# A long convolution in a fused four-layer kernel: nine of sixteen heads convolved during combine and norm, stored by ScalarE and multiplied on GpSimd

## The edit

Nine heads (`STORED`) are convolved before the normed rows are complete: six ahead of the turning of the first four batches, three between the two halves of it. ScalarE copies their PSUM banks to SBUF (`store_y`), GpSimd multiplies them there by q in place (`times_q`), and VectorE only sums them over i (`sum_stored`). The other seven heads go through `weigh` as before, on four pairs of banks. Every head's Toeplitz matrix has a place of its own, ten of them are loaded right after the context rows, before the end of the expert stage, and six after the results. GpSimd makes the pairs of heads 0 and 1 within the expert stage; the pairs of the others have six buffers. The loops over heads are unrolled.

```diff
 HC = 16
 CW = 8
 LC = 2 * P
-TB = 4
+EARLY_T = 10
+KVB = 6
+STORED = 9
...
         ctx_l = cT[:, :, :].rearrange("p c (b n) -> p c b n", b=B)
-        kv = [wall[:, at1 + 2048 + 1024 * i: at1 + 3072 + 1024 * i].rearrange("p (c n) -> p c n", c=2)
-              for i in range(2)]
-        toep = [wall[:, at1 + 4096 + 256 * i: at1 + 4352 + 256 * i] for i in range(TB)]
+        kv = ([hT[:, i, :].rearrange("p (c n) -> p c n", c=2) for i in range(2)]
+              + [wall[:, at1 + 1024 * i: at1 + 1024 * (i + 1)].rearrange("p (c n) -> p c n", c=2)
+                 for i in list(range(4)) + [8, 9]])
         prod = [wall[:, at1 + 5120 + 512 * i: at1 + 5632 + 512 * i] for i in range(2)]
...
+        at_y = at1 + 2176
+        y_conv = [wall[:, at_y + 1024 * i: at_y + 1024 * (i + 1)].rearrange("p (c n) -> p c n", c=2)
+                  for i in range(STORED)]
+        v_flat = [v_all[:, :, :, :, :].rearrange("p b s g d -> p (b s g d)"),
+                  v_buf[:, :, :, :, :].rearrange("p b s g d -> p (b s g d)")]
+        toep = ([v_flat[0][:, 256 * i:256 * (i + 1)] for i in range(4)]
+                + [v_flat[1][:, 256 * i:256 * (i + 1)] for i in range(6)]
+                + [wall[:, at_t + 256 * i: at_t + 256 * (i + 1)] for i in range(4)]
+                + [wall[:, at_y + 1024 * STORED + 256 * i: at_y + 1024 * STORED + 256 * (i + 1)] for i in range(2)])
...
+        def toep_sem(h):
+            return (0, EARLY_T) if h < EARLY_T else (1 + (h - EARLY_T) // 2, 2)
...
+            def toep_load(h):
+
+                src = bass.AP(tensor=kc.tensor, offset=h * (P - 1 + LC), ap=[[1, P], [1, LC]])
+                sp.dma_start(toep[h], src).then_inc(toep_in[toep_sem(h)[0]], 16)
+
+            for h in range(EARLY_T):
+                toep_load(h)
             sp.wait_ge(M[0]["w2_done"], MOE[0]["tiles"])
-
-            def toep_load(h, p, first=False):
-
-                if not first:
-                    sp.wait_ge(S["conv_done"], 2 * h - 6)
-                src = bass.AP(tensor=kc.tensor, offset=h * (P - 1 + LC), ap=[[1, P], [1, LC]])
-                sp.dma_start(toep[p], src).then_inc(toep_in[p], 16)
-
-            for h in range(TB):
-                toep_load(h, h, True)
             results_in(sp, 0)
+            for h in range(EARLY_T, HC):
+                toep_load(h)
             sp.dma_start(moe_w[1], a["w_moe1"]).then_inc(S["lay1_in"], 16)
             sp.dma_start(sgu, a["sgu"]).then_inc(S["lay1_in"], 16)
             sp.dma_start(sdn, a["sdn"]).then_inc(S["lay1_in"], 16)
-            with sp.Fori(1, HC // TB) as i:
-                for k in range(TB):
-                    toep_load(TB * i + k, k)
             rows_out(sp, 3)
...
+        def product(pool, h, c):
+
+            if h >= 2 + KVB:
+                pool.wait_ge(S["conv_done"], 2 * (h - KVB) + 2)
+            k = ctx_l[:, c, :, CW * h:CW * (h + 1)]
+            pool.tensor_tensor(kv[kv_of(h)][:, c, :].rearrange("p (b i j) -> p b i j", b=B, i=CW),
+                               k.unsqueeze(3).to_broadcast([P, B, CW, CW]),
+                               k.unsqueeze(2).to_broadcast([P, B, CW, CW]),
+                               ALU.mult).then_inc(S["kv_done"], 1)
+
+        def kv_of(h):
+            return h if h < 2 else 2 + (h - 2) % KVB
+
+        BANK = {h: (1, 0, 2)[h % 3] for h in range(STORED)}
+        for i, h in enumerate(range(STORED, HC)):
+            BANK[h] = (3, 1, 0, 2)[i % 4]
+        BEFORE = {h: max(g for g in range(h) if BANK[g] == BANK[h])
+                  for h in range(HC) if any(BANK[g] == BANK[h] for g in range(h))}
+
+        def bank_of(h):
+            return BANK[h]
+
+        def pow_rstd(pool, n, part=None):
 
             for i, (norm, lo, hi) in enumerate(NORM_PARTS):
-                if norm == n:
+                if norm == n and (part is None or (lo > 0) == part):
...
@@ -448,6 +481,10 @@
                 for t in range(XB):
                     gather(t)
                 for t in range(n):
+                    if t == 6:
+                        pool.wait_ge(S["ctxl_in"], 16)
+                    if 6 <= t < 10:
+                        product(pool, (t - 6) // 2, t % 2)
                     if t + XB < n:
                         gather(t + XB)
                     scatter(t)
@@ -485,28 +522,35 @@
-            pool.wait_ge(S["ctxl_in"], 16)
             pool.wait_ge(M[0]["w2_done"], MOE[0]["tiles"])
-
-            def products(h, p, first=False):
-                if not first:
-                    pool.wait_ge(S["conv_done"], 2 * (h - 1))
-                cols = slice(CW * h, CW * h + CW) if isinstance(h, int) else bass.ds(h * CW, CW)
+            for h in range(2, 8):
                 for c in range(2):
-                    k = ctx_l[:, c, :, cols]
-                    pool.tensor_tensor(kv[p][:, c, :].rearrange("p (b i j) -> p b i j", b=B, i=CW),
-                                       k.unsqueeze(3).to_broadcast([P, B, CW, CW]),
-                                       k.unsqueeze(2).to_broadcast([P, B, CW, CW]),
-                                       ALU.mult).then_inc(S["kv_done"], 1)
-
-            products(0, 0, True)
-            products(1, 1, True)
-            products(2, 0)
-            pow_rstd(pool, 2)
-            with pool.Fori(1, HC // 2 - 1) as i:
-                products(2 * i + 1, 1)
-                products(2 * i + 2, 0)
-            products(HC - 1, 1)
+                    product(pool, h, c)
+            pow_rstd(pool, 2, 0)
+            for h in range(8, 10):
+                for c in range(2):
+                    product(pool, h, c)
+            pow_rstd(pool, 2, 1)
+            for h in range(10, 14):
+                for c in range(2):
+                    product(pool, h, c)
+
+            def times_q(h):
+
+                if h == 0:
+                    pool.wait_ge(S["tr_copied"], 3 * B)
+                pool.wait_ge(S["y_stored"], 2 * h + 2)
+                q = hT[:, :, :].rearrange("p c (b n) -> p c b n", b=B)[:, :, :, CW * h:CW * (h + 1)]
+                for c in range(2):
+                    y = y_conv[h][:, c, :].rearrange("p (b j i) -> p b j i", b=B, j=CW)
+                    pool.tensor_tensor(y, y, q[:, c].unsqueeze(2).to_broadcast([P, B, CW, CW]), ALU.mult
+                                       ).then_inc(S["y_times_q"], 1)
+
+            for h in range(STORED):
+                times_q(h)
+                if h < HC - 14:
+                    for c in range(2):
+                        product(pool, 14 + h, c)
             pow_rstd(pool, 3)
             moe_pool(pool, 1)
...
-            def weigh(h, k):
-
-                cols = slice(CW * h, CW * h + CW) if isinstance(h, int) else bass.ds(h * CW, CW)
+            def weigh(h, turn):
+
+                cols = slice(CW * h, CW * h + CW)
                 pv = [prod[c].rearrange("p (b j i) -> p b j i", b=B, j=CW) for c in range(2)]
+                k = bank_of(h)
                 for c in range(2):
                     dve.wait_ge(S["conv_done"], 2 * h + c + 1)
-                    if not (isinstance(h, int) and h == 0):
-                        dve.wait_ge(S["convT_done"], 2 * h - 1 + c)
+                    if turn:
+                        dve.wait_ge(S["conv_read"], 2 * turn - 1 + c)
                     q = hT[:, c, :].rearrange("p (b n) -> p b n", b=B)[:, :, cols]
                     y = bk(2 * k + c).rearrange("p (b i j) -> p b j i", b=B, i=CW)
                     dve.tensor_tensor(pv[c], y, q.unsqueeze(2).to_broadcast([P, B, CW, CW]), ALU.mult
                                       ).then_inc(S["conv_used"], 1)
                 for c in range(2):
-                    dve.wait_ge(S["conv_used"], 2 * h + c + 1)
-                    dve.tensor_reduce(convT[:, c, :, cols], pv[c], AX.X, ALU.add).then_inc(S["convT_done"], 1)
+                    dve.wait_ge(S["conv_used"], 2 * turn + c + 1)
+                    dve.tensor_reduce(convT[:, c, :, cols], pv[c], AX.X, ALU.add).then_inc(S["conv_read"], 1)
+
+            def sum_stored(h):
+
+                for c in range(2):
+                    dve.wait_ge(S["y_times_q"], 2 * h + c + 1)
+                    dve.tensor_reduce(convT[:, c, :, CW * h:CW * (h + 1)],
+                                      y_conv[h][:, c, :].rearrange("p (b j i) -> p b j i", b=B, j=CW),
+                                      AX.X, ALU.add).then_inc(S["convT_done"], 1)
 
             dve.wait_ge(S["tr_copied"], 3 * B)
-            for h in range(TB):
-                weigh(h, h)
-            with dve.Fori(1, HC // TB) as i:
-                for k in range(TB):
-                    weigh(TB * i + k, k)
+            done = 0
+            for turn, h in enumerate(range(STORED, HC)):
+                weigh(h, turn)
+                for _ in range(2 if turn < 2 else 1):
+                    sum_stored(done)
+                    done += 1
+            assert done == STORED
...
-            copy_rows(act, 2)
+
+            def store_y(h):
+
+                k = bank_of(h)
```

(69 more changed lines are left out.)

## The program it belongs to

```python
def _L1_xattn_ref(k, v, q, ssm_kernel, D, head_dim):     # k = v = ctx_2048, q = layernorm(x)
    B, HD, L = k.shape                                    # 8, 128, 256
    H = HD // head_dim                                    # 16 heads of 8 rows
    fft_size = 2 * L
    k_ = k.reshape(B, H, head_dim, L)
    v_ = v.reshape(B, H, head_dim, L)
    q_ = q.reshape(B, H, head_dim, L)
    kv = jnp.einsum('bhil,bhjl->bijhl', k_, v_)
    y = irfft(rfft(kv, n=fft_size) * rfft(ssm_kernel, n=fft_size), n=fft_size)[..., :L]
    out = y + kv * D[None, None, None, :, None]
    out = jnp.einsum('bijhl,bhil->bjhl', out, q_)
    return out.reshape(B, H * head_dim, L)

x = x + _L0_xattn_ref(_layernorm(x), ctx_2048, ...)
x = x + _L0_ffn_ref(_layernorm(x), ...)
x = x + _L1_xattn_ref(ctx_2048, ctx_2048, _layernorm(x), ssm_kernel, D, 8)
x = x + _L1_ffn_ref(_layernorm(x), ...)
```

## The kernel as it stood

| | |
|---|---|
| time, median of 3 runs | 560.38 us (558.84 to 562.96) |
| the profiled execution | 566.62 us, span 564.8 us |
| busy over the span | PE 80%, VectorE 45%, ScalarE 31%, GpSimd 29% |
| 345 to 376 us (combine, norm, turning) | PE 16.82, VectorE 16.83, ScalarE 3.69, GpSimd 14.71 us busy; PE clock 0.77 |
| 376 to 414 us (convolution) | PE 35.24, VectorE 37.82, ScalarE 0.14, GpSimd 22.38 us busy; PE clock 0.96 |
| 414 to 440 us (adding back, norm, routing) | PE 21.84, VectorE 14.98, ScalarE 6.82, GpSimd 2.01 us busy; PE clock 0.61 |

### Profiler output for the unedited kernel

How to read it: one execution, slowest core, us unless ns; L and a number is a source line. 1 busy time by engine, 2 the same in 40 slices (tenths; PEclk the granted TensorE clock), 3 DMA queues, 4 the chain that set the end, 5 groups by cost and what they waited for, 6 DMA issues and landing times.

```text
span 564.8 us, 8299 instructions
## 1 busy us (share of the span) xinstructions
PE 450.5 (80%) x2522; PEld 301.7 (53%) x2523; DVE 253.0 (45%) x705; ACT 173.5 (31%) x341; POOL 162.3 (29%) x163
## 2 busy tenths in 40 slices
PE   4992485988998751999999997659969798999970
PEld 1471152544554440899999995224437575555540
DVE  2293561666664348111111110789984711222224
ACT  0220052666666610333333331010003113344420
POOL 1100000000000102266666655248700076223330
PEclk9995586999999975699999999859975989999995
DMA  9939788458300198122222222953111034111116
GB/s 288 191 61 137 124 315 219 66 84 224 55 15 2 38 371 350 41 66 76 65 74 73 66 66 76 387 222 51 32 37 39 0 106 99 44 41 46 44 49 223
DMA packets 42481, 64.45 MB, mean 114 GB/s; under 512 B 24731, under 2 KB 35387, under 8 KB 41019
## 3 DMA queue, kind: packets, MB, share of 16 engines
q1 hardware_dynamic: 33670, 49.35, 31.1%
q0 software_dynamic: 5184, 14.16, 8.6%
q10 hardware_dynamic: 3600, 0.59, 0.6%
HBM read 50.50 MB, written 13.39 MB: 113 GB/s over the span
## 4 chain that ended last, share of the span: by engine, by line
PE 64%; DVE 12%; DMA 9%; issue 6%; ACT 3%; SPq 2%; ACTq 1%; POOL 1%; DVEq 0%; POOLq 0%
PE st_ps L1225 13%; PE bank L1196 11%; PE bank L1376 6%; PE bank L1201 5%; PE st_ps L1260 4%; DMA wall<-msplit 3%; PE st_ps L1360 3%; DVE mx L798 2%; PE bank L1281 2%; PE st_ps L1177 2%; PE bank L1296 2%; DMA parts<-results 2%; ACT wall L1038 2%; PE bank L1212 2%; DMA wall<-q_parts_by_row 1%
## 5 line engine op out<-in xcount | busy, mean ns | idle before, releaser
L1225 PE MATMUL st_ps<-wall,parts 128*128 (+1 forms) x340 | 86.8, 387 | 0.7 <-DVE parts L704 0.7
L443 POOL DMA_INDIRECT results<-parts,dst_row x54 | 52.8, 978 | 92.3 <-ACT parts L991 92.3
L1225 PEld LDWEIGHTS st_ps<-wall,parts 128*128 128x128 f32 (+1 forms) x340 | 58.8, 191 | 13.5 <-issue 8.6
L1196 PEld LDWEIGHTS bank<-parts,h_sb 128*128 128x128 f32 x496 | 63.4, 201 | 3.3 <-ACT parts L972 1.8
L1196 PE MATMUL bank<-parts,h_sb 128*128 128x128 f32 x496 | 64.1, 285 | 1.0 <-ACT parts L972 1.0
L683 DVE COPY h_sb<-wall 128x1024 f32 x31 | 21.5, 694 | 92.3 <-PE bank L1196 91.2
L798 DVE TENSOR_REDUCE mx<-bank 128x2 f32<-128x448 f32 x64 | 38.1, 620 | 43.9 <-PE bank L1334 43.5
L1360 PE MATMUL st_ps<-wall 118*128 118x256 bf16 x256 | 44.7, 281 | 16.4 <-DMA wall<-msplit 14.5
L437 POOL DMA_INDIRECT parts<-rows,src_row x31 | 42.9, 1385 | 27.6 <-DVE src_row L668 18.5
L477 POOL COPY v_buf<-v_all 128x128 f32 (+1 forms) x8 | 2.3, 290 | 144.4 <-PE bank L1376 116.5
L925 ACT ACTIVATE hT<-st_ps 128x256 f32<-128x256 f32 x32 | 11.7, 383 | 102.2 <-PE st_ps L1100 102.0
(11 more groups left out here) (172 smaller groups left out, 729.3 us busy)
## 6 DMA issues: line engine op xcount, KB each, us to landing
wall<-in_w_moe SPq DMA_DIRECT2D x3, 4096.0 KB, 16.0
wall<-in_w_moe SPq DMA_DIRECT2D x1, 4864.0 KB, 17.1
wall<-in_w_moe SPq DMA_DIRECT2D x2, 2048.0 KB, 7.4
parts<-results SPq DMA_DIRECT2D x16, 256.0 KB, 5.0
wall<-k_parts_by_row SPq DMA_DIRECT2D x8, 384.0 KB
rows<-h_sb SPq DMA_DIRECT2D x8, 256.0 KB, 5.1
wall<-kernels_with_d SPq DMA_DIRECT2D x16, 128.0 KB, 3.2
wall<-in_q_rows SPq DMA_DIRECT2D x3, 512.0 KB
```

Source lines behind the costliest of these rows:

```text
L443: pool.indirect_dma_start(yd[:, :], bass.IndirectOffsetOnAxis(dst_row[:, t:t + 1], 0), y_sb[p], None).then_inc(m["stored"][p], 16)
L1196: ins = pe.matmul(bk(p)[:, P * i:P * (i + 1)], w1_now[p][:, w0:w0 + P], xTs[p][:, P * c:P * (c + 1)], start=(c == 0), stop=(c == KD - 1))
L1225: ins = pe.matmul(bk(6 + p)[:, 0:D], hidden[p][0:r, P * c:P * (c + 1)], weights[0:r, bass.ds(e, 1), w0:w0 + D].rearrange("p o n -> p (o n) ...
```

## Forecast, written ahead of the run

VectorE was taken to bound the convolution: first product at 378.7, plus 27.4 us of work and about 4 of waiting, ends at 410 against 414.4 us, some 4.4 saved. Forecast 556.0 us, range 552 to 560.5.

## On the chip

The kernel now needs 1.5% more time.

The changed kernel takes 571.54 us (median of 4 runs, 568.43 to 577.88) against 561.67 us of the kernel before beside it: a ratio of 1.0149, 95% interval 1.0102 to 1.0196. It is slower by 1.5%, where 0.8% less was forecast.

A forecast was written before the change was run, and what follows sets the result against it.

The forecast's parts named there:

- VectorE bounds the convolution: Convolution: VectorE works without a gap, 2.38 us a head, 38.1 us in all; 46 operations left take 27.4 us, 10.7 less.
- about 4 us of waiting: Convolution: VectorE's sums of heads 1 to 3 wait about 3 us for GpSimd; head 9's partial product costs one more.
- the end lies 4.4 us earlier: End of the convolution: 378.7 + 27.4 + about 4 = 410 us, against 414.4 before.
- ahead of the convolution nothing that counts moves: Before the convolution: results gathered as before, GpSimd's scatter done at 348.6 and head 7's product by 361, before the norm.
- The price of convolving three heads between the two halves of turning the normed rows: Row turns on PE: heads 6 to 8 take 7.7 us, so VectorE's first product comes near 378.7, 2.5 us later.
- the ten loads ahead of the end of the expert stage cost nothing: Expert stage: no cost of these loads was stated; results were said to be gathered as before.
- The strongest way to the other side: GpSimd beside VectorE: multiplications at 1.5 us, chain ending near 416, last sum near 418, kernel 564 us; no separate chance.
- chain of thirty multiplications: GpSimd after the norm: free at 370.7, 1.04 us each, multiplication by q of head 8 ending near 403.

## Afterwards

### Why the prediction was wrong

The main cause: GpSimd's multiplications for the pairs of heads 2 to 9, moved beside the combine and the norm, held VectorE there. With these sixteen multiplications left out of the changed kernel (its output is then not the right one, its other work is the same), VectorE's first product of the convolution came 22.83 us after the first combine operation instead of 31.81, and the ratio to the kernel before went from 1.0149 to 0.9946. Twelve multiplications more of the same kind in the kernel before, with nothing else of the change, stretched that distance from 20.92 to 28.66 us and made that kernel 1.9% slower (1.1% to 2.8%).

- **That VectorE bounds the convolution, at 0.595 us an operation, and that 18 of 64 operations leave it: right.** The forecast for the stretch from VectorE's first product to its last reduction was 27.4 us of work and about 4 us of waiting, 31.4 us; it measured 31.40 us, against 38.19 us before. That it agrees to the tenth is partly luck: GpSimd, forecast to be free of the norm at 370.7 us, was free at 378.42 us, and only because VectorE began late by about as much did its sums wait no longer than forecast.
- **That the end lies 4.4 us earlier: wrong.** It came at 418.96 us instead of 410, and all of the difference arose before VectorE's first product, which was forecast at 378.7 us and came at 387.56 us.
- **The step that failed: that ahead of the convolution nothing that counts moves.** GpSimd's twelve multiplications were counted as done in time for the norm, and they were (362.84 us). What they did to the engine beside them was not counted. The results reached SBUF at 355.7 us, and the first combine operation, 0.48 us alone, lasted 7.38 us, until GpSimd's twelve multiplications were done. The four rescalings of the first half (the last step of the norm), beside four more multiplications, took 4.14 us instead of 1.38. Compared with the kernel before, the eight combine operations up to the statistics took 10.18 us instead of 5.68, so 4.5 us more, and the rescaling 2.8 us more; a further 3.6 us lie between the last rescaling and the first product, of which 2.2 us stay when the sixteen multiplications are left out. Sum: 10.9 us, more than the 6.8 us gained in the convolution.
- **The price of convolving three heads between the two halves of turning the normed rows: about right.** 2.5 us were forecast. With the sixteen multiplications left out, PE took 7.73 us for the three heads, 7.7 forecast, and the first product came 22.83 - 20.92 = 1.9 us later after the first combine operation than in the kernel before. In the changed kernel PE had also been idle for six microseconds behind the sixth head, as VectorE was held; its granted clock had fallen to 0.50, 1.2 of 2.4 GHz, and the passes of the next head stood up to 1.7 us apart instead of 0.86.
- **That the ten loads ahead of the end of the expert stage cost nothing: wrong, and smaller.** They were not weighed; only the reading back of the expert results was named, as unchanged. Queued before the expert stage, they stretched its first gather of rows from 3.08 to 5.69 us. With the loads held back until that stage had begun, the gather took 3.01 us and the kernel 566.59 us, a ratio of 1.0084 (1.0037 to 1.0130), whose interval overlaps that of the change. About 1.7 us of the cost comes back when the results are read: 6.51 to 6.60 us from the last copy of the expert stage to the first combine operation in the four kernels with the early loads, 8.26 and 8.06 us in the two that load four of them just ahead of the results. How much the loads cost in the end is not settled to better than that: without them the gather took between 3.01 and 3.69 us, and PE's clock in one expert tile also differed between these traces.
- **The strongest way to the other side** was named as GpSimd needing 1.5 us for each multiplication beside VectorE. Its multiplications by q took 1.27 us, not 1.04, and delayed VectorE's sums by 2.6 us; that lay within what the forecast allowed for waiting and was not the cause. Its chain of thirty multiplications, forecast to end near 403 us (30 x 1.04 from 370.7 gives 402), began 7.7 us late and ended at 412.64 us. The engine that lost time beside the other was VectorE.

With the pairs left out and the loads held back, the kernel ran at 0.9895 of the time before (0.9795 to 0.9995); the forecast had been 556.0 / 560.38 = 0.992. So a gain of the size that was worked out shows once the sixteen multiplications are not done at all and the loads come later; where else the pairs could be made was not tried. As the change stands, what the move of GpSimd's work took from VectorE is larger.

The rows that warned stood in the trace of the kernel before: four rescalings of the second half took 4.26 us at 370.72, beside GpSimd's pairs, and the same four of the first half 1.38 us without them.

```profile
364.57 1.38 DVE L543 TENSOR_SCALAR h_sb<-x_sb,mv,rstd 128x256 f32<-128x256 f32 x4
...
370.72 4.26 DVE L543 TENSOR_SCALAR h_sb<-x_sb,mv,rstd 128x256 f32<-128x256 f32 x4 [1.13 <-POOL rstd L422]
```

One combine operation there, beside two multiplications of GpSimd, took 1.26 us instead of 0.48.

The Trainium skill, "SBUF — State Buffer", section "Who interferes with whom", says that a VectorE instruction with two inputs in SBUF contends with a GpSimd instruction that reads SBUF, that one in a two-port mode, which copies and tensor-with-scalar operations can enter, contends with GpSimd too, and that a reduction does not. This trace agrees: the combine (two inputs in SBUF) and the rescaling were held, while VectorE's reductions took 0.68 us beside GpSimd's multiplications and 0.70 us in the kernel before with GpSimd idle. By the Trainium skill's rule in that section the second to issue waits until the first has finished. In the kernel before a combine operation waited for no more than one multiplication; in the changed kernel it waited through some seven, not one. What decides between the two is not shown.

### What to carry to other kernels

That GpSimd is idle does not make work moved to it free: look at what VectorE does in the same stretch. If VectorE's operations there have all their inputs in SBUF and lie on the path, put GpSimd's queue where VectorE reduces or multiplies out of PSUM: both took 0.68 us beside GpSimd's multiplications and 0.70 us with GpSimd idle. A long row of multiplications can hold one VectorE operation for as long as the row lasts. To find the price beforehand, look in the trace of the kernel before for the same VectorE line with and without GpSimd beside it.

### What the runs showed that was not expected

- A single combine operation waited for all of GpSimd's row of multiplications: 7.38, 7.41 and 7.86 us in three kernels, 0.48 us where GpSimd was idle. The rescaling got in between GpSimd's instructions, at about 1.1 us each, close to the 1.04 us of one multiplication; alone it takes 0.41 us.
- GpSimd hardly noticed: twelve multiplications in 11.99 us while VectorE waited.
- The early pairs of heads 0 and 1 met VectorE too: its copies of 128x1024 in the expert stage took 1.39 to 1.66 us beside these four multiplications instead of 0.69. What that cost was not tried.
- GpSimd's multiplication in place, of a stored tile by q, is slower than that of two broadcast context tiles (1.03 us median). By source line in the changed kernel:

```profile
L546 POOL TENSOR_TENSOR wall<-wall,hT x18: 1262/1267/1271, 386.6 to 411.4; 128x512 f32<-128x512 f32 x18
```
